# Half of the first weight moved behind the input, and a shorter last chain of the first norms

**Profile.** How to read it: one execution, slowest core, us unless ns; L and a number is a source line. 1 busy time by engine, 2 the same in 40 slices (tenths; PEclk the granted TensorE clock), 3 DMA queues, 4 the chain that set the end, 5 groups by cost and what they waited for, 6 DMA issues and landing times.

```text
span 1651.3 us, 19275 instructions
## 1 busy us (share of the span) xinstructions
PE 1549.9 (94%) x7363; PEld 725.7 (44%) x7363; DVE 1368.9 (83%) x1912; ACT 840.7 (51%) x784; POOL 154.5 (9%) x115
## 2 busy tenths in 40 slices
PE   0149999999999999999999999999999999999999
PEld 0125444444444444444445544444444444444455
DVE  6988867766777777897998999989999889899951
ACT  2317565664555555563545654454555554554530
POOL 0220000000000000000000110111222210122220
PEclk9759999999999999999999999999999999999999
DMA  9966877778666666457997699999999999999974
GB/s 366 395 231 239 302 276 272 274 273 285 240 239 245 257 268 257 203 207 248 329 328 249 219 341 338 334 282 276 297 308 297 330 343 336 293 292 304 287 220 91
DMA packets 173836, 461.16 MB, mean 279 GB/s; under 512 B 53552, under 2 KB 67120, under 8 KB 173744
## 3 DMA queue, kind: packets, MB, share of 16 engines
q1 hardware_dynamic: 143776, 422.12, 67.7%
q0 software_dynamic: 20128, 35.44, 12.7%
q10 hardware_dynamic: 9840, 2.36, 1.0%
HBM read 264.85 MB, written 192.68 MB: 277 GB/s over the span
## 4 chain that ended last, share of the span: by engine, by line
PE 92%; SPq 3%; DMA 2%; DVE 2%; ACTq 0%; issue 0%; ACT 0%; DVEq 0%
PE psum L1187 44%; PE psum L1209 40%; PE psum L1214 6%; SPq L325 3%; DMA x_mem<-in_x 2%; DVE spikes_mem L696 1%; PE psum L1165 1%; PE psum L1225 1%; PE psum L1154 1%; SPq L330 0%; ACTq L571 0%; ACT mem L538 0%; PE psum L1109 0%; DVE x_mem L806 0%; DVE mem L850 0%
## 5 line engine op out<-in xcount | busy, mean ns | idle before, releaser
L1187 PE MATMUL psum<-mem 128*128 128x512 fp8e4 (+1 forms) x3432 | 733.8, 376 | 0.6 <-ACT mem L538 0.6
L1187 PEld LDWEIGHTS psum<-mem 128*128 128x128 f16 x3432 | 335.3, 98 | 396.7 <-ACT mem L538 2.2
L831 DVE BATCH_NORM_STATS2 mem<-mem 128x6 f32<-128x512 f32 x540 | 337.8, 682 | 149.5 <-ACT mem L538 149.1
L538 ACT ACTIVATE mem<-psum 128x1536 f32<-128x1536 f32 (+1 forms) x188 | 272.7, 1451 | 319.6 <-PE psum L1187 318.5
L551 ACT ACTIVATE x_mem<-x_mem,affine 128x1568 f32<-128x1568 f32 x192 | 310.4, 1686 | 90.4 <-DMA x_mem<-h_spill 84.5
L923 DVE SCALAR_TENSOR_TENSOR lif_state<-x_mem 128x784 f32<-128x784 f32 x288 | 270.2, 974 | 49.8 <-ACT x_mem L551 49.3
L926 DVE SCALAR_TENSOR_TENSOR x_mem<-lif_state,x_mem 128x784 f32<-128x784 f32 x288 | 268.6, 974 | 0.6
L1209 PE MATMUL psum<-mem,w_hi 128*128 128x512 fp8e4 x756 | 204.3, 379 | 0.0
L1209 PE MATMUL psum<-spikes_mem,w_lo 128*128 128x512 fp8e4 x756 | 204.3, 379 | 0.0
L1209 PE MATMUL psum<-spikes_mem,w_hi 128*128 128x512 fp8e4 x756 | 204.3, 379 | 0.0
L1209 PE MATMUL psum<-mem,w_lo 128*128 128x512 fp8e4 x756 | 204.3, 379 | 0.0
(11 more groups left out here) (159 smaller groups left out, 718.3 us busy)
## 6 DMA issues: line engine op xcount, KB each, us to landing
x_mem<-h_spill SPq DMA_DIRECT2D x96, 1568.0 KB, 12.2
h_spill<-mem SPq DMA_DIRECT2D x180, 768.0 KB, 3.9
x_mem<-in_x SPq DMA_DIRECT2D x111, 588.0 KB, 11.9
mem<-in_x POOLq DMA_DIRECT2D x46, 588.0 KB, 12.4
out<-mem SPq DMA_DIRECT2D x46, 588.0 KB, 6.1
h_spill<-mem SPq DMA_DIRECT2D x12, 784.0 KB, 7.0
mem<-in_x POOLq DMA_DIRECT2D x14, 294.0 KB, 7.0
out<-mem SPq DMA_DIRECT2D x14, 294.0 KB, 4.7
```

The source lines that it names most:

```text
L538: act.activation(there, here, ACT.Copy).then_inc(g1_read, 1)
L831: ins = dve.bn_stats(h_stats[:, m, T + (s - 1) * BLOCKS + i, :], stage[:, j % STAGES, i * BANK:(i + 1) * BANK])
L1187: ins = pe.matmul(here[:, i, :], w[:, k, m * P:(m + 1) * P], spikes1[:, s % SPIKE_RING, k, i * size:(i + 1) * size], start=(n == 0), stop= ...
```

**Timings so far.**

| what | before |
|---|---|
| time, median of 3 runs | 1651.99 us (1651.91 to 1652.85) |
| profiled execution: its time, its span | 1653.07 us, 1651.3 us |
| TensorE (PE) busy | 1549.9 us, 94% |
| VectorE (DVE) busy | 1368.9 us, 83% |
| ScalarE (ACT) busy | 840.7 us, 51% |
| DMA, GB/s in the first three slices of 41 us | 366, 395, 231 |

**Computes.**

```python
def lif(x_seq):                      # scan over the time steps
    v = v + (x - v) / TAU;  s = (v - V_TH >= 0);  v = v * (1.0 - s)

g = x.reshape(B, 16, C // 16, H, W)  # _gn: per sample
h = ((g - mean(g)) / sqrt(var(g) + eps)).reshape(x.shape)
h = batchnorm(h, fc2_gamma, fc2_beta)
h = lif(h)
h = einsum('tbcn,hc->tbhn', h, fc1_w) + fc1_b
h = batchnorm(h, fc1_gamma, fc1_beta)
h = lif(h)
out = x + einsum('tbhn,ch->tbcn', h, fc2_w) + fc2_b
```

**Modification.** Of the four parts of fc1_w, two (rows 0 to 5) still come between pieces of tile 2. The other two are queued after the last piece of x. Their rows 6 to 11 are scaled and rounded to the high half by ScalarE, subtracted for the low half by VectorE, both in the layout in which they lie, and turned by transposing DMAs, two for each row: three rows before the first store of hidden rows, three after the fourth. TensorE waits for row m's turning before the product of row m of tile 0. The last chain of the norms folds the chunks on VectorE before one matmul sums the partitions, with the divisor in the matrix; independent operations no longer wait for each other; the batch norm's shift is formed at once for tile 0 and later for the other tiles. ScalarE normalises two of tile 0's first three chunks instead of one. Tile 1's normalising moves partly behind the first rows.

```diff
-W_PARTS = {(2, t): t for t in range(4)}
+W_PARTS = {(2, t): t for t in range(2)}
 W1_PART = HC // 4
+
+EARLY_ROWS = HC // 2
+LATE_ROWS = HC - EARLY_ROWS
+SPLIT_FIRST = LATE_ROWS // 2
...
-BUSY = (12, 3, 8, 8)
+BUSY = (12, 2, 6, 8)
...
-FIRST_CHUNKS = (1, 2, 0)
+FIRST_CHUNKS = (1, 0, 2)
...
+        w1_by_chunk = w1_nat.rearrange("p m (q k) -> p m k q", k=KC)
+        late_words = LATE_ROWS * C // 2
...
+            for i in range(2, 4):
+                load_weight(0, i)
+
+            def turn_row(i):
+                at_row = (slice(None), slice(None), slice((EARLY_ROWS + i) * P, (EARLY_ROWS + i + 1) * P))
+                sp.wait_ge(w1_high_set, i + 1)
+                sp.dma_start_transpose(w1_hi[at_row], w1_high[:, i, :]).then_inc(w1_row_turned[i], 16)
+                sp.wait_ge(w1_low_set, i + 1)
+                sp.dma_start_transpose(w1_lo[at_row], w1_low[:, i, :]).then_inc(w1_row_turned[i], 16)
...
-            reload(XRING)
+            for i in range(SPLIT_FIRST):
+                turn_row(i)
...
+                    if s == 0 and m == FIRST - 1:
+                        for i in range(SPLIT_FIRST, LATE_ROWS):
+                            turn_row(i)
+                        reload(XRING)
...
-            for i in range(4):
+            for i in range(2):
                 sum_magnitudes(0, i)
             act.wait_ge(w_scales, 1)
-            for m in range(HC):
+            for m in range(EARLY_ROWS):
...
             act.wait_ge(gn_sums, 4)
-            act.activation(gn_rstd[:, AT:GROUPS], psum[:, GN_BANK + 1, 0:GROUPS - AT], ACT.Sqrt, scale=0.25 / C,
-                           bias=eps[:, 0:1]).then_inc(root_out, 1)
-            act.activation(gn_var[:, AT:GROUPS], psum[:, GN_BANK + 1, 0:GROUPS - AT], ACT.Identity, scale=0.25 / C,
-                           bias=eps[:, 0:1]).then_inc(var_out, 1)
-            act.wait_ge(bn_sums, 1)
-            act.activation(tiny[:, 3, 0:KC], tiny[:, 7, 0:KC], ACT.Sqrt, scale=0.25 / (G * T), bias=eps[:, 0:1]
+            act.activation(gn_rstd[:, AT:GROUPS], psum[:, GN_BANK + 1, 0:REST], ACT.Sqrt, scale=1.0, bias=eps[:, 0:1]
                            ).then_inc(root_out, 1)
+            sum_magnitudes(0, 2)
+            act.wait_ge(bn_spread, 1)
+            act.activation(tiny[:, 3, 0:KC], tiny[:, 2, 0:KC], ACT.Sqrt).then_inc(root_out, 1)
+            sum_magnitudes(0, 3, 0, 1)
...
-            normalise(0, 0)
+            for k in FIRST_CHUNKS[1:]:
+                normalise(0, k)
             for e in range(KC, 3 * KC):
                 normalise(0, e)
             keep_pieces(0)
             for e in range(3 * KC, T * KC):
                 normalise(0, e)
             keep_pieces(1)
+            sum_magnitudes(0, 3, 1)
+
+            def round_row(i):
+                m = EARLY_ROWS + i
+                act.wait_ge(w_scales, 2)
+                act.activation(w1_high[:, i, :].rearrange("p (k q) -> p k q", k=KC), w1_by_chunk[:, m, :, :], ACT.Copy,
+                               scale=scale1[:, 0, m:m + 1]).then_inc(w1_high_set, 1)
+
             for e in range(T * KC // 2):
                 normalise(1, e)
             keep_pieces(2)
-            for e in range(T * KC // 2, T * KC):
+            for i in range(SPLIT_FIRST):
+                round_row(i)
+            keep_pieces(3)
+            for i in range(SPLIT_FIRST, LATE_ROWS):
+                round_row(i)
+            for e in range(T * KC // 2, T * KC - KC):
                 normalise(1, e)
-            keep_pieces(3)
-            for s in range(LAST):
+
+            left = [(1, e) for e in range(T * KC - KC, T * KC)] + [(2, e) for e in range(T * KC)]
+            for m in range(FIRST, HC):
+                keep_hidden(JOB[0, m])
+                for se in left[2 * (m - FIRST):2 * (m - FIRST) + 2]:
+                    normalise(*se)
+            for i in range(LATE_ROWS):
+                act.wait_ge(w1_row_turned[i], 32)
+            for s in range(1, LAST):
                 for m in range(HC):
-                    if JOB[s, m] >= FIRST:
-                        keep_hidden(JOB[s, m])
+                    keep_hidden(JOB[s, m])
...
-                            weight_scales(0, scale1, HC)
+                            weight_scales(0, scale1, 0, EARLY_ROWS)
                             dve.wait_ge(par2_loaded, 48)
                             link(dve.tensor_scalar(beta1, par2[:, 2, :], 1.0 / TAU, None, ALU.mult))
+                            link(dve.tensor_scalar(gain16, par2[:, 1, :], math.sqrt(4.0 * GROUPS) / TAU, None, ALU.mult))
...
+            def mark(ins):
+
+                count[0] += 1
+                ins.then_inc(dve_step, 1)
+                return count[0]
+
+            def settle(n):
+                dve.wait_ge(dve_step, n)
...
+            by_slot = [v.rearrange("p (s k) -> p k s", k=KC) for v in (mu_b, a_b, b_b)]
+            mu_set = mark(dve.tensor_tensor(mu_b, st[:, 1, :], st[:, 4, :], ALU.add))
+            apart = mark(dve.tensor_tensor(a_b, st[:, 1, :], st[:, 4, :], ALU.subtract))
+            settle(mu_set)
+            dve.tensor_reduce(folded[:, 0, :], by_chunk(mu_b), AX.X, ALU.add).then_inc(gn_sums, 1)
+            mark(dve.tensor_tensor(m2_b, st[:, 2, :], st[:, 5, :], ALU.add))
+            settle(apart)
+            settle(mark(dve.tensor_tensor(a_b, a_b, a_b, ALU.mult)))
+            within = mark(dve.scalar_tensor_tensor(out=m2_b, in0=m2_b, scalar=4.0 / PN, in1=a_b, op0=ALU.mult, op1=ALU.add))
             dve.wait_ge(gn_sums, 2)
-            link(dve.scalar_tensor_tensor(out=by_chunk(mu_b), in0=over_chunks(sums, rest), scalar=-1.0 / C,
-                                          in1=by_chunk(mu_b), op0=ALU.mult, op1=ALU.add))
-            link(dve.tensor_tensor(a_b, mu_b, mu_b, ALU.mult))
-            link(dve.scalar_tensor_tensor(out=a_b, in0=m2_b, scalar=4.0 / PN, in1=a_b, op0=ALU.mult, op1=ALU.add))
-            dve.sem_inc(gn_sums, 1)
-            link(dve.tensor_scalar(away_b, sums, -1.0 / C, None, ALU.mult))
-            newton_rsqrt(rstd_b, var_b, tmp_b_groups, 1)
-
-
-            bn_sum, bn_var, bn_rstd, bn_tmp, bn_scale, bn_square, bn_shift = (tiny[:, i, 0:KC] for i in (1, 2, 3, 4, 5, 7, 8))
-            dve.wait_ge(ahead_q_sum, KC)
-            link(dve.tensor_tensor(by_chunk(mu_b), by_chunk(mu_b), over_chunks(rstd_b, rest), ALU.mult))
-            link(dve.tensor_tensor(tmp_b_groups, rstd_b, rstd_b, ALU.mult))
-            link(dve.tensor_tensor(by_chunk(mu_b), by_chunk(mu_b), over_slots(pivot_away, rest), ALU.add))
-            link(dve.tensor_tensor(by_chunk(b_b), by_chunk(m2_b), over_chunks(tmp_b_groups, rest), ALU.mult))
-            link(dve.tensor_reduce(past_pivot, mu_b.rearrange("p (s k) -> p k s", k=KC), AX.X, ALU.add))
-            link(dve.tensor_tensor(a_b, mu_b, mu_b, ALU.mult))
-            link(dve.scalar_tensor_tensor(out=a_b, in0=b_b, scalar=4.0 / PN, in1=a_b, op0=ALU.mult, op1=ALU.add))
-            link(dve.tensor_reduce(bn_square, a_b.rearrange("p (s k) -> p k s", k=KC), AX.X, ALU.add))
-            link(dve.tensor_tensor(bn_tmp, past_pivot, past_pivot, ALU.mult))
-            link(dve.tensor_tensor(bn_square, bn_square, ahead_squares, ALU.add))
-            link(dve.scalar_tensor_tensor(out=bn_square, in0=bn_tmp, scalar=-1.0 / GROUPS, in1=bn_square,
-                                          op0=ALU.mult, op1=ALU.add))
-            dve.sem_inc(bn_sums, 1)
-            link(dve.tensor_scalar(bn_var, bn_square, 0.25 / GROUPS, EPS, ALU.mult, ALU.add))
-            link(dve.scalar_tensor_tensor(out=bn_sum, in0=pivot_away, scalar=-float(GROUPS), in1=past_pivot,
-                                          op0=ALU.mult, op1=ALU.add))
-            link(dve.scalar_tensor_tensor(out=gn_shift, in0=gn_away, scalar=0.5, in1=gn_rstd, op0=ALU.mult, op1=ALU.mult))
-            newton_rsqrt(bn_rstd, bn_var, bn_tmp, 2)
-            link(dve.scalar_tensor_tensor(out=bn_scale, in0=bn_rstd, scalar=1.0 / TAU, in1=par2[:, 1, :],
-                                          op0=ALU.mult, op1=ALU.mult))
-            link(dve.scalar_tensor_tensor(out=bn_shift, in0=bn_sum, scalar=-0.5 / (G * T), in1=bn_scale,
-                                          op0=ALU.mult, op1=ALU.mult))
-            link(dve.tensor_tensor(bn_shift, bn_shift, beta1, ALU.add))
+            from_mean = mark(dve.scalar_tensor_tensor(out=by_chunk(mu_b), in0=over_chunks(sums, REST), scalar=-4.0,
+                                                      in1=by_chunk(mu_b), op0=ALU.mult, op1=ALU.add))
+            mark(dve.tensor_scalar(away_b, sums, -4.0, None, ALU.mult))
+            settle(max(within, from_mean))
+            settle(mark(dve.tensor_tensor(a_b, mu_b, mu_b, ALU.mult)))
+            settle(mark(dve.tensor_tensor(a_b, a_b, m2_b, ALU.add)))
+            dve.tensor_reduce(folded[:, 1, :], by_chunk(a_b), AX.X, ALU.add).then_inc(gn_sums, 1)
+            dve.wait_ge(root_out, 1)
...
```

(210 more changed lines are left out.)

30 lines of the change are left out of this document (12 added, 18 removed).

**Estimate beforehand.** Two stretches before the first products were taken to set the start of TensorE's long unbroken work: 5.9 us earlier, less 2 us of later stall, 1652.0 - 5.9 + 2.0 = 1648.1. Predicted 1648.0 us, range 1645.3 to 1651.5.

**After the run.** About level: a run takes 0.5% more time than it did.

| | before | after |
|---|---|---|
| time, median of 5 runs each | 1651.97 us (1651.32 to 1652.85) | 1660.58 us (1658.98 to 1661.38) |
| profiled execution: its time, its span | 1653.07 us, 1651.3 us | 1659.53 us, 1657.5 us |
| last statistic done, chain of the norms begins | 111.02 us | 107.86 us |
| chain, from there to the affine of tile 0 | 10.15 us | 6.91 us |
| TensorE starts on row 4 of tile 0 | 138.75 us | 132.31 us |

The changed kernel is slower: ratio 1.005, 95% interval 1.0039 to 1.0061. The table shows where: TensorE is 6.44 us ahead when it starts on row 4 of tile 0, and 7.23 us behind when ScalarE copies row 0 of tile 1, the thirteenth row. Within 50 us, 13.7 us were lost.

A forecast was written before the change was run, and what follows sets the result against it.

The forecast's parts named there:

- VectorE's last statistic: While x streams in: two weight parts move behind x, so the last statistic comes 2 x 1.44 = 2.9 us earlier.
- the chain of small operations: Last statistic to tile 0's affine, 10.15 us: fewer VectorE steps and shorter TensorE sums, less one hand-over, save 3.0 us.
- the term for what is lost later: Hidden rows of tile 0: turnings queued ahead of the stores stall TensorE by 2 us, which is not recovered.
- six turnings of about 1 us each: Before the first store: six turning transfers, about 1 us each to issue, partly hidden under the rounding.
- The price by width: Turning transfers: 1536 columns took 3.9 us to issue, so 384 columns take a quarter, about 1 us.
- The prediction's way to end slower: Small turnings cost 3.9 us each, six 23 us, some 12 us reaching TensorE: about 1658 us; chance of slower 0.11.

The follow-up runs named there:

- the short chain alone: Changed kernel with fc1_w whole between pieces of x, no late loads, rounding or turnings, and the earlier SyncE and ScalarE order after tile 0: 1649.31 us, ratio 0.9985.

**Why the prediction was wrong.**

The main cause of the loss: the twelve transposing DMAs that turn the late weight rows were put ahead of the stores of the hidden rows in SyncE's queue, the second six of them together with a reload of x. Those stores free the four stages that ScalarE copies TensorE's results into, so TensorE stood idle for 8.92 us in two stalls and worked 4.55 us longer at a lower clock after them, which is more than the 6.44 us that the change had won. Without the turnings, with copies of the early weight rows in place of the late ones and all else kept, the kernel took 1646.26 us; with them, 1660.58.

- The prediction expected VectorE's last statistic 2.9 us earlier, as two of four weight parts, with a gap of 1.44 us each, no longer stood between the pieces of x. That was right: 111.02 us became 107.86, 3.16 us.
- It expected the chain of small operations after that to lose 3.0 us. That was right: 10.15 us became 6.91, 3.24 us. With the short chain alone the kernel took 1649.31 us against 1651.92, so most of that reaches the end.
- The step that failed is the term for what is lost later, "I estimate 2 us of stall in TensorE". It measured 13.5 us by the trace and 14.3 us by the runs with and without the turnings. For the first stall the mechanism was named, turnings ahead of the first store and a stage with no slack, and its size was wrong; the second stall and the slow clock after both stood at nothing, without a reason given.
- First, six turnings of about 1 us each, partly hidden under ScalarE's rounding of the late weight rows, were to leave 2 us of stall. A turning of 384 columns, priced as a quarter of one of 1536 that took 3.9 us to issue, took 1.25 us, and the six 7.8 us, from 132.08 to 139.87 us. The larger error was the overlap: with the stores in a queue of their own the first one left at 134.29 us, behind these turnings at 139.91, so about 2 us of the 7.8 were hidden. The stall was 5.07 us.
- The price by width had no ground either. The other large turning of the kernel before, of the same width, took only 1.45 us (issue in ns, min/median/max):

```profile
L569 ACTq DMA_TRANSPOSE w_hi<-lif_state x3: 1430/1451/1532, 283.8 to 377.1; - x3
```

- So the 3.9 us, taken by the second of two large ones in a row, was no price of its width, and what made it is open. Between 1.25 and 1.45 us lies a factor of four in width, though on two different queues.
- Second, only the first group was looked at. The second six turnings and the reload of x stand before the fifth store: its data was ready at 145.50 us and it was issued at 157.24. With the reload moved behind the seventh store the kernel took 1655.20 us, so this order was worth 5.4 us.
- Third, a stall was priced at its length alone. After 5.07 us of idle the next row ran at a mean granted clock of 0.59 of full speed, for most of it at the lower of the two levels of 1.2 and 2.4 GHz, and took 6.84 us instead of 4.00. TensorE had run at 1.00 up to the stall. The Trainium skill, TensorE: Matmul & The Clock Gate, section HAM oscillation, describes this, a wait for data after which the next stretch starts at the lower clock; the trace agrees, though the wait here was for PSUM to be emptied.
- The prediction's way to end slower, turnings that do not shrink with their width, gave about 1658 us. That this lies near 1660.58 is luck: it rested on 3.9 us for each turning, which took 1.25 us, and it had neither the second group nor the clock.

With the stores of tile 0 issued by GpSimd, and the same turnings, the kernel took 1650.66 us in the median. So 9.9 of the 14.3 us came back through the order and issue time in one queue alone; by the means of the runs it is 8.4 of 14.1, as three of ten took some 4.6 us longer. The 4.4 us that stay are no part of the two stalls, which are gone, but a new one: beside the stores the turnings landed later, so TensorE waited 2.19 us for the weights of row 7 and then ran one row in 5.93 us instead of 4.00. That the two together, 4.1 us, are all of these 4.4 was not tried by itself.

**What to carry to other kernels.**

A queue that issues transfers worked as a serial engine here: before something is put into it, ask which waiting buffer the next entry frees, and count the issue time and the waits of everything ahead of it. Price small transfers by a row of their own size, or by their count rather than their bytes, and a stall of TensorE of some microseconds by its length plus the slow row behind it. Work that is taken off the start of a kernel is not gone: half a weight left a stretch where it cost some 3 us and came back, here, where the transfers had no slack.

**What was not expected of the hardware.**

- A transposing DMA took 1.25 us of SyncE's queue for 128 x 384 half-precision elements and 1.45 us for 128 x 1536 on ScalarE's, four times the data; a plain store of 784 KB took 0.54 us in the median on GpSimd's.
- With 784 KB stores issued beside them from another queue, the six turnings of the weights' low halves took 5.9 us in the median to land instead of 2.4 us, and 2.95 us to issue instead of 1.26.
- Idle stretches of 5.07, 3.85 and 2.19 us were all followed by a row at a lower mean clock: 0.59, 0.71 and 0.71. An idle stretch of 0.53 us, in the kernel with the later reload, was not: 1.00.
